# Eight small layers on eight cores: order of the first attention's set-up, and products on ones around the scores of 32 rows

## The edit

The identity is no longer loaded: GpSimd makes it from ones. The four `chosen` matrices are zeroed by GpSimd and filled by ScalarE, instead of two by each; ScalarE does it before it copies the turned input. The keys' weights become the second transfer of ScalarE's queue instead of the fourth, the order of some GpSimd fills changes, and TensorE's first products wait for the ones alone. In the first attention ScalarE copies the last turned maxima before the sixth exponential instead of after it. Products on ones: one before the retention's scores and one more after its first, 8 instead of 6 before the last attention's scores, 3 between their halves (new), 12 instead of 13 after them, and 12 instead of 8 before the first output product (the second keeps 8).

```diff
-WARM = {... "r1": 7, "r1_half": 0, "r1_first": 1, "r1_each": 0, ...
-        "b1_scores": 6, "b1_turned": 13, "b1_y": 8, "f7": 6}
+WARM = {... "r1": 7, "r1_split": 1, "r1_half": 0, "r1_first": 2, "r1_each": 0, ...
+        "b1_scores": 8, "b1_blocks": 3, "b1_turned": 12, "b1_y": 12, "b1_second": 8, "f7": 6}
@@ gpsimd
             pool.memset(ones[:], 1.0).then_inc(sem["ones"], 1)
+            pool.wait_ge(*sem.at("ones", 1))
+            pool.affine_select(ident[:], ones[:], [[-1, P]], ALU.is_equal, 0.0, base=0, channel_multiplier=1).then_inc(sem["ident_in"], 1)
+            for of in chosen:
+                pool.memset(of.bitcast(F32), 0.0).then_inc(sem["chosen"], 1)
             pool.memset(row_neg[:], 0.0).then_inc(sem["ones"], 1)
-            for of in chosen[2:4]:
-                pool.memset(of.bitcast(F32), 0.0).then_inc(sem["ones"], 1)
-            pool.memset(v_ones[:], 1.0).then_inc(sem["v_ones"], 1)
-            pool.memset(v_pad[:], 0.0).then_inc(sem["v_pad"], 1)
...
             rstd_of("a0")
-            pool.wait_ge(*sem.at("ident_in", 16))
+            pool.memset(v_ones[:], 1.0).then_inc(sem["v_ones"], 1)
             pool.wait_ge(*sem.at("low_in", 16))
-            for n, of in enumerate(chosen[0:2]):
-                pool.tensor_tensor(of..., ident..., group_rows..., ALU.mult).then_inc(sem["chosen"], 1)
-            pool.wait_ge(*sem.at("ones", 2))
             pool.tensor_tensor(picked, ...).then_inc(sem["chosen"], 1)
+            pool.memset(v_pad[:], 0.0).then_inc(sem["v_pad"], 1)
@@ scalar
             act.dma_start(x[:, 1, :], T["hidden"][P:S, :]).then_inc(sem["x_in_1"], 16)
-            act.dma_start(ident[:], T["ident"]).then_inc(sem["ident_in"], 16)
+            act.dma_start(W["a0_k"][:, :, 0:C], tiles_of("a0_k", CT)).then_inc(sem["a0_k_in"], 16)
             act.dma_start(row_marks[:], T["row_marks"]).then_inc(sem["low_in"], 16)
-            act.dma_start(W["a0_k"][:, :, 0:C], tiles_of("a0_k", CT)).then_inc(sem["a0_k_in"], 16)
...
             load_table(ACT.Exp)
+            act.wait_ge(*sem.at("ident_in", 1))
+            act.wait_ge(*sem.at("chosen", 4))
+            for m, groups in enumerate((slice(0, 3, 2), slice(1, 4, 2), slice(0, 2), slice(2, 4))):
+                copy(chosen[m].rearrange("p (h g d) -> p h g d", g=4, d=DIM)[:, :, groups],
+                     ident[:].rearrange("p (h a d) -> p h a d", a=1, d=DIM).to_broadcast([P, 8, 2, DIM]), "a0_stacked_act")
             x_turned("a0")
-            for m in range(2):
-                copy(chosen[2 + m]..., ident..., "a0_stacked_act")
...
             exp(4, 2)
+            neg_turned(3)
             exp(5, 1)
-            neg_turned(3)
             exp(6, 2)
@@ tensor
-            pe.wait_ge(*sem.at("ones", 2))
+            pe.wait_ge(*sem.at("ones", 1))
             keep_warm(WARM["start"])
...
             pe.wait_ge(*sem.at("mean_cols", 1))
+            keep_warm(WARM["r1_split"], XB[:, 2 * P:])
             for o in range(TILES):
                 kept(o, 0)
...
                 if h == 1:
+                    keep_warm(WARM["b1_blocks"], O0)
                     pe.wait_ge(*sem.at("b1_q_by_1", 16))
...
             for t in range(TT):
-                keep_warm(WARM["b1_y"], O0)
+                keep_warm(WARM["b1_second" if t else "b1_y"], O0)
                 pe.wait_ge(*sem.at(f"b1_head_T_{t}", 16 * CT))
```

More of the change, by code:

```diff
@@ L52 @@
 WARM = {"start": 6, "a0": 0, "x": 1, "a0_turned": 3, "a0_tok": 0, "a0_att": 2, "a0_y": 0, "f1": 2, "b0": 7,
-        "b0_turned": 4, "f3": 1, "r1": 7, "r1_half": 0, "r1_first": 1, "r1_each": 0, "f5": 0, "b1": 1,
-        "b1_scores": 6, "b1_turned": 13, "b1_y": 8, "f7": 6}
+        "b0_turned": 4, "f3": 1, "r1": 7, "r1_split": 1, "r1_half": 0, "r1_first": 2, "r1_each": 0, "f5": 0, "b1": 1,
+        "b1_scores": 8, "b1_blocks": 3, "b1_turned": 12, "b1_y": 12, "b1_second": 8, "f7": 6}
 LAYERS = ("a0", "f1", "b0", "f3", "r1", "f5", "b1", "f7")
@@ L135, in build @@
         ident = sb("ident", [P, P])
-        row_marks = sb("row_marks", [P, 22])
-        low_rows, low_half, head_rows, group_rows = row_marks[:, 0:1], row_marks[:, 1:2], row_marks[:, 2:6], row_marks[:, 6:22]
+        row_marks = sb("row_marks", [P, 6])
+        low_rows, low_half, head_rows = row_marks[:, 0:1], row_marks[:, 1:2], row_marks[:, 2:6]
         ones, spare = sb("ones", [P, P]), sb("spare", [P, 1])
@@ L369, in _ @@
             rstd_of("a0")
-            pool.wait_ge(*sem.at("ident_in", 16))
+            pool.memset(v_ones[:], 1.0).then_inc(sem["v_ones"], 1)
             pool.wait_ge(*sem.at("low_in", 16))
-            for n, of in enumerate(chosen[0:2]):
-                pool.tensor_tensor(of.rearrange("p (a g r) -> p a g r", a=8, g=4), ident[:].rearrange("p (a g r) -> p a g r", a=8, g=1).to_broadcast([P, 8, 4, DIM]),
-                                   group_rows[:, 4 * n:4 * n + 4].rearrange("p (a g r) -> p a g r", a=1, r=1).to_broadcast([P, 8, 4, DIM]),
-                                   ALU.mult).then_inc(sem["chosen"], 1)
-            pool.wait_ge(*sem.at("ones", 2))
             pool.tensor_tensor(picked, ones[:].rearrange("p (i n) -> p i n", i=1).to_broadcast([P, QUADS, P]),
                                head_rows.rearrange("p (i n) -> p i n", n=1).to_broadcast([P, QUADS, P]), ALU.mult).then_inc(sem["chosen"], 1)
+            pool.memset(v_pad[:], 0.0).then_inc(sem["v_pad"], 1)
             pool.wait_ge(*sem.at("f0_in", 48))
@@ L491, in ffn1 @@
                     copy(hid_high[:, o % 2, :], hid[:, o % 2, :], f"{p}_hid_high")
-            act.wait_ge(*sem.at("ones", 2))
+            act.wait_ge(*sem.at("ones", 1))
             load_table(ACT.Exp)
-            x_turned("a0")
-            act.wait_ge(*sem.at("ident_in", 16))
-            act.wait_ge(*sem.at("ones", 4))
-            for m in range(2):
-                copy(chosen[2 + m].rearrange("p (h g d) -> p h g d", g=4, d=DIM)[:, :, 2 * m:2 * m + 2],
-                     ident[:].rearrange("p (h a d) -> p h a d", a=1, d=DIM).to_broadcast([P, 8, 2, DIM]), "a0_stacked_act")
+            act.wait_ge(*sem.at("ident_in", 1))
[3 more added lines that the diff above has]
+                     ident[:].rearrange("p (h a d) -> p h a d", a=1, d=DIM).to_broadcast([P, 8, 2, DIM]), "a0_stacked_act")
+            x_turned("a0")
             def query_high(c):
@@ L841, in _ @@
             x_turned("a0")
-            dve.wait_ge(*sem.at("low_in", 16))
             def maximum(n, pair):
@@ L848, in neg_low @@
             def neg_low(o):
+                if o == 0:
+                    dve.wait_ge(*sem.at("low_in", 16))
                 dve.wait_ge(*sem.at("a0_neg_high", o + 1))
@@ L1188, in ffn1 @@
                     down(o)
-            pe.wait_ge(*sem.at("ones", 2))
+            pe.wait_ge(*sem.at("ones", 1))
             keep_warm(WARM["start"])
-            pe.wait_ge(*sem.at("ident_in", 16))
+            pe.wait_ge(*sem.at("ident_in", 1))
             turned("a0")
@@ L1290, in _ @@
             channels("a0_q", XB, W["a0_q"], 1)
-            pe.wait_ge(*sem.at("chosen", 2))
-            pe.wait_ge(*sem.at("a0_stacked_act", 2))
+            pe.wait_ge(*sem.at("ones", 2))
+            pe.wait_ge(*sem.at("a0_stacked_act", 4))
             pe.wait_ge(*sem.at("a0_k_low", 1))
@@ L1296, in _ @@
             choose(2)
-            pe.wait_ge(*sem.at("a0_stacked_act", 3))
+            pe.wait_ge(*sem.at("a0_stacked_act", 5))
             scores(0, 0)
@@ L1303, in _ @@
             pe.wait_ge(*sem.at("a0_neg", 1))
-            pe.wait_ge(*sem.at("a0_stacked_act", 4))
+            pe.wait_ge(*sem.at("a0_stacked_act", 6))
             scores(2, 0)
@@ L1307, in _ @@
             neg_turned(0)
-            pe.wait_ge(*sem.at("a0_stacked_act", 5))
+            pe.wait_ge(*sem.at("a0_stacked_act", 7))
             scores(3, 2)
@@ L1316, in _ @@
             choose(7)
-            pe.wait_ge(*sem.at("chosen", 3))
-            pe.wait_ge(*sem.at("a0_stacked_act", 6))
+            pe.wait_ge(*sem.at("chosen", 5))
+            pe.wait_ge(*sem.at("a0_stacked_act", 8))
             pe.wait_ge(*sem.at("a0_stacked_dve", 2))
@@ L1322, in _ @@
             scores_turned(1, 0)
-            pe.wait_ge(*sem.at("a0_stacked_act", 7))
+            pe.wait_ge(*sem.at("a0_stacked_act", 9))
             pe.wait_ge(*sem.at("a0_v_in", 16))
@@ L1327, in _ @@
             scores(4, 2)
-            pe.wait_ge(*sem.at("a0_stacked_act", 8))
+            pe.wait_ge(*sem.at("a0_stacked_act", 10))
             neg_turned(1)
@@ L1610, in layouts @@
     p = np.arange(P)
-    a["ident"] = np.eye(P, dtype=np.float32)
     h = np.ones((1, 1), np.float32)
@@ L1618, in layouts @@
     a["diff"] = np.minimum(k - t, 0).astype(np.float32)
-    group_rows = np.tile(np.array([1, 0, 1, 0, 0, 1, 0, 1, 1, 1, 0, 0, 0, 0, 1, 1], np.float32), (P, 1))
     low_half = np.where(p % (2 * STRIP) < STRIP, 0.0, -1.0).astype(np.float32)[:, None]
@@ L1622, in layouts @@
     low_rows = np.where(p % STRIP < DIM, 0.0, -1.0).astype(np.float32)[:, None]
```

(2 more changed lines are left out.)

## The computation

```python
# a0: attention, 16 heads of 16           x += softmax(q k^T / 4) v Wo
# f1: linear layer                        x += norm(x) (w * scale)^T + bias
# b0: attention, 4 wide heads of 64       x += attn(x) Wo + bo
# f3: the same linear layer
# r1: retention with decay, ternary weights, chunks of 128
# f5: gated feed-forward, hidden 1024, Hadamard transform of the hidden
# b1: differential attention over depth, 16 heads x 2 halves x 8 deep
# f7: the same gated feed-forward
scores = jnp.einsum('bhqd,bhkd->bhqk', q, k) * SCALE      # a0
probs = jax.nn.softmax(scores, axis=-1)
attn = jnp.einsum('bhqk,bhkd->bhqd', probs, v)
```

## The kernel as it stood

| | us |
|---|---|
| median of 2 runs | 197.0 (195.53 to 198.48) |
| the profiled execution's own time | 197.84 |
| its span on the slowest core | 195.0 |
| spans of the 8 cores | 188.6 to 195.0 |
| TensorE busy in the span | 172.1 |
| VectorE, ScalarE, GpSimd busy | 109.5, 89.1, 52.6 |

### Profiler output for the unedited kernel

How to read it: one execution, slowest core, us unless ns; L and a number is a source line. 1 busy time by engine, 2 the same in 40 slices (tenths; PEclk the granted TensorE clock), 3 DMA queues, 4 the chain that set the end, 5 groups by cost and what they waited for, 6 DMA issues and landing times.

```text
span 195.0 us, 3408 instructions; the slowest of 8 cores (188.6 to 195.0 us)
## 1 busy us (share of the span) xinstructions
PE 172.1 (88%) x1354; PEld 141.4 (73%) x1354; DVE 109.5 (56%) x258; ACT 89.1 (46%) x177; POOL 52.6 (27%) x54
## 2 busy tenths in 40 slices
PE   6999996999989879979997999994999937999993
PEld 5677765668767668957667998782788726879992
DVE  1359481247789884777566534544894651044342
ACT  2344756419357939673243444315295330024330
POOL 7532999003700027993220000304000000010000
PEclk9999999999999999996699999999579995899999
DMA  5889899910000000000000000065500032000001
GB/s 139 219 129 302 235 303 350 276 41 6 2 0 0 0 3 0 0 0 3 0 0 3 0 2 3 3 155 114 57 0 3 15 91 55 0 0 3 0 0 54
DMA packets 21791, 12.51 MB, mean 64 GB/s; under 512 B 12944, under 2 KB 20496, under 8 KB 21776
## 3 DMA queue, kind: packets, MB, share of 16 engines
q1 hardware_dynamic: 17808, 10.98, 21.8%
q10 hardware_dynamic: 3968, 1.33, 2.7%
HBM read 10.73 MB, written 1.57 MB: 63 GB/s over the span
## 4 chain that ended last, share of the span: by engine, by line
PE 63%; DMA 11%; DVE 10%; ACT 8%; POOL 3%; issue 2%; ACTq 1%; POOLq 0%; SPq 0%; DVEq 0%
PE SE L1166 12%; PE O L1092 7%; PE O L1176 4%; PE O L1258 4%; DMA w_a_k<-in_a_k 4%; PE SE L1092 4%; DMA k_high_plain<-k_tokens 3%; DMA v_ones<-o_heads 2%; PE SE L1465 2%; PE SE L1201 2%; PE SE L1135 2%; PE XY L1111 2%; PE O L1151 2%; PE SE L1566 2%; PE SE L1508 1%
## 5 line engine op out<-in xcount | busy, mean ns | idle before, releaser
L340 POOL TENSOR_TENSOR rstd<-spread_of,half_pow 128x2 f32<-128x2 f32 x7 | 5.7, 812 | 90.9 <-DVE spread_of L694 90.9
L1092 PE MATMUL SE<-ones 128*128 128x256 f32 x92 | 25.4, 414 | 1.6 <-POOL row_neg L361 1.6
L1092 PEld LDWEIGHTS SE<-ones 128*128 128x128 f32 x92 | 18.3, 209 | 4.0 <-POOL row_neg L361 1.6
L1092 PE MATMUL O<-ones 128*128 128x256 f32 x66 | 19.3, 458 | 0.0
L1092 PEld LDWEIGHTS O<-ones 128*128 128x128 f32 x66 | 15.5, 238 | 3.5 <-issue 0.6
L1176 PE MATMUL O<-w_high,hid_parts 128*128 128x256 f32 x64 | 13.9, 285 | 0.8 <-DVE hid_parts L833 0.8
L1166 PE MATMUL SE<-xT_high,w_high 128*128 128x256 f32 x64 | 13.1, 286 | 0.3
L1166 PE MATMUL SE<-xT_low,w_high 128*128 128x256 f32 x64 | 12.8, 282 | 0.0
L1166 PE MATMUL SE<-xT_high,w_low 128*128 128x256 f32 x64 | 12.7, 280 | 0.0
L831 DVE TENSOR_TENSOR heads_out<-SE,heads_out 128x256 f32<-128x256 f32 x16 | 6.8, 424 | 9.9 <-ACT heads_out L487 9.6
L487 ACT ACTIVATE heads_out<-SE 128x256 f32<-128x256 f32 x16 | 6.2, 386 | 12.2 <-PE SE L1166 11.8
(11 more groups left out here) (311 smaller groups left out, 409.6 us busy)
## 6 DMA issues: line engine op xcount, KB each, us to landing
w_low_raw<-in_w SPq DMA_DIRECT2D x2, 1024.0 KB, 12.3
w_a<-in_w SPq DMA_DIRECT2D x1, 1024.0 KB, 12.2
ternary_q_raw<-in_r_q SPq DMA_DIRECT2D x1, 512.0 KB, 7.5
ternary_k_raw<-in_r_k SPq DMA_DIRECT2D x1, 512.0 KB, 8.0
ternary_o_raw<-in_r_o SPq DMA_DIRECT2D x1, 512.0 KB, 7.6
w_a_q<-in_a_q SPq DMA_DIRECT2D x1, 256.0 KB, 4.8
w_a_v<-in_a_v SPq DMA_DIRECT2D x1, 256.0 KB, 6.6
w_a_o<-in_a_o SPq DMA_DIRECT2D x1, 256.0 KB, 7.6
```

Source lines behind the costliest of these rows:

```text
L340: pool.tensor_tensor(rstd[:], spread_of[:], half_pow[:], ALU.pow).then_inc(sem[f"{p}_rstd"], 1)
L1092: pe.matmul(to[:, 0:2 * P], ones[:], ones[:].rearrange("p (a n) -> p a n", a=1).to_broadcast([P, 2, P]), start=True, stop=True)
```

## Measured

The edit saved 2.6% of the run time.

| | before | after |
|---|---|---|
| median | 197.8 us (10 runs) | 191.0 us (11 runs, 190.06 to 191.59) |
| ratio after to before | | 0.9736, 95% interval 0.9705 to 0.9766 |
| profiled execution's own time | 197.84 us | 191.28 us |
| spans of the 8 cores | 188.6 to 195.0 us | 185.5 to 189.5 us |
| mean granted clock of the 8 cores | 0.938 to 0.964 | 0.972 to 1.000 |

The ratio leaves disturbed runs out (one of before took 209 us), so it is nearer to one than the two medians are; it puts the gain at about 5.2 us (2.64% of 196 to 198 us). The forecast was 193.8 us, 3.2 us less than before.

What follows compares the result with a forecast made beforehand. The prediction took TensorE to bound the kernel, with the wait that ends last in each stretch deciding. Its terms, 1.3 + 0.3 + 0.6 + 1.0 = 3.2 us, gave 193.8 us, range 190.6 to 196.9 us.

Steps and rivals of the forecast that it cites:

- the outcome that had been given 0.38: Whole kernel: the changed kernel is faster by over 2%, chance 0.38.
- First attention, forecast 1.3 us: First attention: keys' weight wait of 0.35 us goes, copy ahead of exponential saves about 0.8 us; together 1.3 us, fairly sure.
- The first products on ones would start 0.2 us sooner: Set-up of the first attention: TensorE's first products on ones start about 0.2 us sooner, counted within the 1.3 us.
- Retention, forecast 0.3 us: Retention: two more products fill gaps of about half a microsecond and hold the clock at best on some cores; 0.3 us.
- Products around the scores, forecast 0.6 us: Last attention: one product fewer gives about 0.5 us, a held clock up to 1.9 us; counted as 0.6 us.
- ScalarE's copies as the next limit: Last attention: a clock held between the scores brings up to 1.9 us before ScalarE's copies bind.
- The sentence on the way to be slower: Last attention: clock falls later, second scores come about 1.4 us later, twelve products run slow; 198.5 us.
- Ahead of the output product, forecast 1.0 us of a possible 2.9: Last attention: twelve products in an idle 4.14 us wait; 2.9 us if the clock holds, counted as 1.0 us.

## Afterwards

### Why the prediction was right in its direction, and too small

The main cause of the measured gain is TensorE's clock. In the profiled execution before, each of the eight cores fell to the lower level at three or four places, 26 times in all; after, none at more than one place, six times in all. TensorE was busy as long (172.1 and 171.9 us on the slowest core), with 20 instructions more. The changed kernel took 191.0 us, ratio 0.9736 (0.9705 to 0.9766), about 5.2 us less; 193.8 us was forecast, 3.2 us less. The result lies inside the range of 190.6 to 196.9 us, near its lower end, and in the outcome that had been given 0.38, not in the likeliest one (within 2%, 0.57). On the two slowest cores the parts came to 1.2 us in the first attention, where neither had lost the clock, and 1.75 - 1.89 + 4.55 = 4.4 us in the stages where the one before had lost it. The forecast had 1.3, 0.3, 0.6 and 1.0 us for the four. So three of its four terms were far off, one with the wrong sign, and that the sum came no further from the result is partly luck.

- **First attention, forecast 1.3 us.** The parts were there: the keys' wait of 0.35 us went (it had been up to 0.98 us on other cores), and copying the turned maxima ahead of an exponential cut TensorE's wait from 1.77 to 1.02 us. On the two slowest cores they gave 1.2 us. What the step left out, because its rows came from one core, is the clock. Core 1 kept it in this stage; five others fell to the lower level there, four behind that wait and one already ahead of it, behind another idle stretch of 1.45 us, and ended the stage at 44.4 to 46.0 instead of 42.3 to 43.2 us. On the four the rest of the stage took 11.7 to 11.8 us instead of 10.4. After the change none fell and all ended the stage at 41.2 to 41.7 us. The exchange alone, put into the kernel before, made it 1.9 us faster (ratio 0.9901, 0.9854 to 0.9947) with no core falling there; as seven instead of five then fell in the retention, why it gained more than 0.8 us is not shown. The whole set-up with the exchange and no products gave 0.9847 (0.9721 to 0.9974), 3.0 us at the middle.
- **The first products on ones would start 0.2 us sooner.** They did (1.38 instead of 1.56 us), but it bought nothing: the queries' first product began at 7.96 to 8.44 us, as before (7.85 to 8.46). VectorE's second normalised tile took 1.01 instead of 0.41 us, as the last section shows.
- **Retention, forecast 0.3 us, "at best on some cores".** This term was mis-sized by most: two products in gaps of about half a microsecond kept the clock on seven of eight cores, and the stage took 11.3 instead of 13.0 to 13.3 us on those that had fallen. With these two products alone taken out of the changed kernel five cores fell again (12.9 to 13.4 us) and three did not (11.3 us). Over eight kernels 23 of 32 cores fell there without them and 1 of 32 with them. The kernel without them took 193.3 us, ratio 0.9797 (0.9669 to 0.9925); that interval reaches the ratio of the whole change, so what they are worth in time alone is not shown.
- **Products around the scores, forecast 0.6 us.** The twelve products ran in 5.45 us, and the turning began 7.2 us after the second half of the scores instead of 10.5. Nothing of it reached the end on the slowest core: there the clock fell later, in a new wait of 2.06 us for ScalarE's copies, and the stage took 22.1 instead of 20.2 us. ScalarE's copies had themselves waited 2.98 us for the values to come back through DRAM, so TensorE, ahead of time, met a transfer that comes as late behind the second half of the scores as before (3.5 to 5.0 us, before 3.8 to 5.2). The forecast named ScalarE's copies as the next limit, but gave the clock in the wait for them no price. That the wait makes the clock fall is read from the traces (all 13 cores that waited 1.69 us or more fell, three of 17 that waited 1.41 us or less); no run took the wait away. With the products around the scores put back as before the kernel took 191.6 us, ratio 0.9698 (0.9597 to 0.9800): no loss. The sentence on the way to be slower named a later fall; it came on three cores, at another place than it said, and cancelled this part instead of the whole.
- **Ahead of the output product, forecast 1.0 us of a possible 2.9.** The discount was too large. The argument was that core 5 of the kernel before had lost its clock after an idle wait of 2.10 us, about what would remain. But the length of the wait alone did not decide: on the changed kernel's cores what remained was up to 2.24 us, and no core fell. Over eight kernels 24 of 32 cores fell here with eight products ahead of the output product and none of 32 with twelve, after waits of up to 2.36 us. The slowest core's way from the products to the second output product went from 15.13 to 10.58 us, 2.95 of these 4.55 us between the two output products. How much this part alone is worth stays open: with eight products instead of twelve the changed kernel took 193.8 us, but its ratio, 0.9798 (0.9683 to 0.9914), reaches that of the whole change.

The slowest of eight cores sets the time, and the forecast took that as a reason for caution: one core that falls is enough. It works the other way too. Before, even the fastest core had three falls; after, the slowest had one. Removing most falls narrowed the spans from 188.6 to 195.0 down to 185.5 to 189.5 us.

The Trainium skill, "TensorE: Matmul & The Clock Gate", section "What's actually happening", says that "the default state is throttled, and activity releases the throttle", and that the monitor does not start anew with a kernel, so that the point of change differs from run to run. This case agrees: in the retention of the kernel before, the same instructions with the same idle gaps (about 0.55, 0.52 and 0.25 us) lost the clock on five cores and not on three.

### What to carry to other kernels

On several cores, read the granted clock of every core by stage before pricing a wait: a wait that could be made 0.8 us shorter on the core in the page cost four others another 1.3 to 1.4 us behind it. Products in short gaps can pay far beyond the gap they fill, but look for the next wait downstream: a stage that arrives earlier may idle there instead, and lose the clock where it costs more; here the next limit was a transfer through DRAM that ScalarE's copies waited for. An exchange of two instructions that shortens a wait can be worth more than the difference: here 1.9 us (1.0 to 2.9) for 0.8 us. And one execution is thin evidence for how often the clock falls: the same instructions lost it on three cores in one and on seven in another.

### What the runs showed of the hardware that was not expected

**VectorE and GpSimd.** The change moved GpSimd's fill of `v_ones` behind the reciprocal roots, beside VectorE's second normalised tile. Timelines of before, core 1, and of after, core 0:

```profile
2.37 0.95 POOL L364 MEMSET v_ones<- 128x1024 f32 x1
5.33 0.41 DVE L743 TENSOR_SCALAR xn<-x,mean_var,rstd 128x256 f32<-128x256 f32 x1
6.19 0.41 DVE L743 TENSOR_SCALAR xn<-x,mean_var,rstd 128x256 f32<-128x256 f32 x1 [0.44 <-POOL rstd L335]
```

```profile
5.51 0.41 DVE L738 TENSOR_SCALAR xn<-x,mean_var,rstd 128x256 f32<-128x256 f32 x1
6.29 0.95 POOL L370 MEMSET v_ones<- 128x1024 f32 x1
6.37 1.01 DVE L738 TENSOR_SCALAR xn<-x,mean_var,rstd 128x256 f32<-128x256 f32 x1 [0.45 <-POOL rstd L335]
```

The same instruction took 1.01 us on all eight cores of after, and ended 0.14 to 0.15 us behind the fill; alone it took 0.41 us. So it did on all 48 cores of the six kernels with the fill at this place, and on all 16 of the two with the fill at 2.4 us it took 0.41 us. The Trainium skill, "SBUF — State Buffer", section "Who interferes with whom", calls the port pair that the two engines share an exclusive lock; the rows agree with that.

**The first products.** The profile shows a granted clock of 1.00 from the start, but the products on ones at 1.56 us ran at about half the later rate. The timeline of before, core 1:

```profile
1.56 5.49 PE L1092 MATMUL SE<-ones 128*128 128x256 f32 x12 [1.56 <-POOL row_neg L361]
```

Six products in 5.49 us are 0.92 us each; eight in 3.72 us late in the kernel are 0.47 us each. At the very start the length of an instruction tells more than the column; why the column does not show the lower level there is not known.
